# A two-layer graph convolution and a mixture of experts: layer 2 in layer 1's form, experts on chosen rows

## What was changed

Layer 2 takes its neighbours as layer 1 does: the output of layer 1 is read back into SBUF, split into three bf16 parts, and the same one-hot matrices and the same lists serve again. In both layers there is one accumulator: it opens with one gathered pair, then takes all ten picked pairs, then the other gathered pairs. The second layer's product with its own rows moves from layer 1's tiles into layer 2's. Normalized rows are written to DRAM (`xnd`); after the search, for each expert a list of its 512 nodes is built with one-hot matmuls, the rows are fetched by indirect DMA, turned, put through the expert, weighted, and added to the output in DRAM by an indirect DMA that accumulates. The diff, cut to its core:

```diff
-UNROLL = 4
-FLYING = 6
-AHEAD = 10
-PEELED = 3 * UNROLL
-MINR = PEELED + UNROLL + 1
-RUN = MAXR + SLOTS + 4
+FLYING = 3
...
+            def gathers(i, j):
+                b, h = j // SUBS, j % SUBS
+                g.wait_ge(S["done"], base_g + i * LAP + (j + 1))
                 g.sem_inc(S["apart_g"], 1)
+                g.wait_ge(S["ready"], base_g + i * LAP + (j + 1))
                 g.sem_inc(S["apart_g"], 1)
+                if h == 0:
+                    g.wait_ge(s_ic[l][b], i * 16 + 16)
+                    g.sem_inc(S["apart_g"], 1)
+                for k in range(PAIR):
+                    g.indirect_dma_start(ring[:, h * PAIR + k, :], None, tables[l],
+                                         bass.IndirectOffsetOnAxis(ic[:, j * PAIR + k:j * PAIR + k + 1], 0))\
+                        .then_inc(s_gather[l][j], 16)
...
+            def pe_pair(k, j):
+                v.wait_ge(S["pairs"], k * PAIRS + (j + 1))
                 if j:
+                    v.wait_ge(S["pa"], k * PAIRS + j)
+                v.tensor_tensor(acc[:, :, :], acc[:, :, :], pp[j % 2][:, :, :], ALU.max).then_inc(S["pa"], 1)
+            def pool_pair(slot, first=None):
+                v.wait_ge(S["ready"], first_pair + slot + (FLYING + 1))
+                v.wait_ge(S["done"], first_pair + slot + SUBS)
+                pair = ring.rearrange("p (h a) d -> p h a d", a=2)[:, bass.ds(slot % SUBS, 1), :, :]\
                     .rearrange("p h a d -> p (h a) d")
                 if first is None:
+                    v.tensor_tensor(acc[:, :, :], acc[:, :, :], pair, ALU.max).then_inc(S["done"], 1)
                 else:
+                    v.scalar_tensor_tensor(acc[:, :, :], carry[:, :].unsqueeze(1).to_broadcast([P, 2, D]), first, pair,
+                                           ALU.min, ALU.max).then_inc(S["done"], 1)
...
-            def one_round(r, side=0, alternating=True):
-                v.wait_ge(S["ready"], r8v + r + 1)
-                v.wait_ge(S["done"], r8v + r + (SLOTS - 1 if alternating else SLOTS))
-                v.tensor_tensor(acc[:, side, :], acc[:, side, :], rings[l][:, bass.ds(r % SLOTS, 1), :].rearrange("p a d -> p (a d)"),
-                                ALU.max).then_inc(S["done"], 1)
-            def rounds(lo, m, first=0):
...
+            def vec_tile(k):
+                q = k % NQ
+                both = v.value_load(both1[0:1, q:q + 1], min_val=MINP // 2 - 2, max_val=NQ * LCAP // 2 * 64)
+                lo, m = both // 64, both % 64
+                if k:
+                    v.wait_ge(S["fin"], k)
+                    v.sem_inc(S["apart_v"], 1)
+                pool_pair(lo, cap[:, q:q + 1])
+                v.wait_ge(S["done"], first_pair + lo + (SUBS + 1))
+                v.sem_inc(S["apart_v"], 1)
+                for j in range(PAIRS):
+                    pe_pair(k, j)
+                    if l and q and j == 4:
+                        add_and_moments(q - 1)
+                    if l and q and j == 6:
+                        normalize(q - 1)
+                v.wait_ge(S["pa"], k * PAIRS + PAIRS)
+                v.sem_inc(S["apart_v"], 1)
+                with v.Fori(1, m + 2) as i:
+                    pool_pair(lo + i)
+                v.wait_ge(S["done"], first_pair + lo + m + (SUBS + 2))
+                v.sem_inc(S["apart_v"], 1)
+                if k:
+                    v.wait_ge(S["aT"], k)
+                if l == 0:
+                    v.tensor_tensor(agg[:, :], acc[:, 0, :], acc[:, 1, :], ALU.max).then_inc(S["fin"], 1)
+                    if q == 0:
+                        v.wait_ge(S["fin"], 1)
+                        cv.link(v.tensor_copy(carry[:, :], agg[:, :]))
                 else:
+                    n = 2 * q
+                    v.tensor_tensor(acc[:, 0, :], acc[:, 0, :], acc[:, 1, :], ALU.max).then_inc(S["merge"], 1)
+                    v.wait_ge(S["merge"], n + 1)
+                    v.tensor_scalar(agg[:, :], acc[:, 0, :], TOP, None, ALU.is_lt).then_inc(S["merge"], 1)
+                    v.wait_ge(S["merge"], n + 2)
+                    v.scalar_tensor_tensor(agg[:, :], acc[:, 0, :], BIG, agg[:, :], ALU.min, ALU.mult)\
+                        .then_inc(S["fin"], 1)
+                    if q == 0:
+                        cv.link(v.tensor_copy(carry[:, :], acc[:, 0, :]))
...
                 v.wait_ge(S["fin"], NQ)
+                v.wait_ge(S["pairs"], NQ * PAIRS)
+                n_high2 = {}
+                for i, (c0, c1) in enumerate(HPARTS):
+                    v.wait_ge(s_hx[i], 32)
+                    for c in range(c0, c1):
+                        cv.link(v.tensor_scalar(hx[0:CN, c, :], hx[0:CN, c, :], TOP, None, ALU.min))
+                        n_high2[c] = cv.do(v.tensor_copy(hot[0:CN, c, 0, :], hx[0:CN, c, :]))
...
+            def pe_tile(k):
+                q = k % NQ
+                pairs(k, (0, 1))
+                neighbours(k - 1)
+                pairs(k, (2,))
+                neighbours_product(k - 1, (0, 1))
+                pairs(k, (3,))
+                neighbours_product(k - 1, (2, 3))
+                pairs(k, (4, 5, 6))
+                if l:
+                    turn_rows(q - 1)
+                pairs(k, (7,))
+                if l:
+                    logits(q - 1)
+                own(k)
...
+                def middle2(c):
+                    b = banks2[c % 3]
+                    if c >= 3:
+                        after(t, ca, n_low2[c - 3])
+                    after(t, cv, n_high2[c])
+                    ct.do(t.matmul(b[0:CN, :], ident[0:CN, 0:CN], hx[0:CN, c, :], start=True, stop=False))
+                    after(a, ct, ct.do(t.matmul(b[0:CN, :], nident[0:CN, 0:CN], hot[0:CN, c, 0, :], start=False, stop=True)))
+                    n_mid2[c] = ca.do(a.activation(hot[0:CN, c, 1, :], b[0:CN, :], ACT.Copy))
+                def low2(c):
+                    b = banks2[c % 3]
+                    after(t, ca, n_mid2[c])
+                    ct.do(t.matmul(b[0:CN, :], ident[0:CN, 0:CN], hx[0:CN, c, :], start=True, stop=False))
+                    ct.do(t.matmul(b[0:CN, :], nident[0:CN, 0:CN], hot[0:CN, c, 0, :], start=False, stop=False))
+                    after(a, ct, ct.do(t.matmul(b[0:CN, :], nident[0:CN, 0:CN], hot[0:CN, c, 1, :], start=False, stop=True)))
+                    n_low2[c] = ca.do(a.activation(hot[0:CN, c, 2, :], b[0:CN, :], ACT.Copy))
+                t.wait_ge(S["h"], NQ)
+                middle2(0)
+                middle2(1)
+                for c in range(NC):
+                    low2(c)
+                    if c + 2 < NC:
+                        middle2(c + 2)
+                    if 1 <= c < 9:
+                        after(t, ca, n_low2[c - 1])
+                        pairs(NQ, (c - 1,))
+                after(t, ca, n_low2[NC - 1])
...
+        def build_list(e):
+            cv.do(v.tensor_tensor(listed[e % 2], vals[:, :, e, :].unsqueeze(3).to_broadcast([P, NQ, 7, 4]),
+                                  inblock[:, :, e, :].unsqueeze(2).to_broadcast([P, NQ, 7, 4]), ALU.mult))
+            n_listed[e] = cv.do(v.tensor_tensor(oned[e % 2], lane[:, :, e:e + 1].to_broadcast([P, NQ, P]),
+                                                lanes.unsqueeze(1).to_broadcast([P, NQ, P]), ALU.is_equal))
+        def sum_list(e):
+            after(t, cv, n_listed[e])
+            if e >= 2:
+                after(t, cv, n_read[e - 2])
+            if e == 1:
+                after(t, ca, n_b1c)
+            for q in range(NQ):
+                n_list[e] = ct.do(t.matmul(sums[e % 2], oned[e % 2][:, q, :],
+                                           listed[e % 2][:, q, :, :].rearrange("p v b -> p (v b)"),
+                                           start=q == 0, stop=q == NQ - 1))
+        def read_list(e):
+            m = fetched[:, e % 2, :]
+            after(v, ct, n_list[e])
+            n_read[e] = cv.link(v.tensor_copy(m, sums[e % 2]))
+            cv.do(v.scalar_tensor_tensor(slot_of[:, e, :], m[:, 4:8], float(P), m[:, 0:4], ALU.mult, ALU.add))
+            cv.do(v.scalar_tensor_tensor(node_of[:, e, :], m[:, 8:12], 32.0, m[:, 12:16], ALU.mult, ALU.add))
+            cv.link(v.tensor_tensor(weight_of[:, e, :], m[:, 16:20], m[:, 20:24], ALU.add))
+            n_lists_of[e] = cv.do(v.tensor_tensor(weight_of[:, e, :], weight_of[:, e, :], m[:, 24:28], ALU.add))
...
+        def turn(e):
+            t.wait_ge(s_rowsin[e % 2], 64 * (e // 2) + 64)
+            for b in range(4):
+                if 4 * e + b >= 2:
+                    t.wait_ge(S["xte"], 4 * e + b - 1)
+                four((pt0, pt1)[b % 2], rows_e[e % 2][:, b, :], "xt")
+        def up(e):
+            t.wait_ge(s_w1[e], 16)
+            t.wait_ge(S["xte"], 4 * e + 4)
+            if e:
+                t.wait_ge(S["ge"], 2 * e)
+            for f in range(FC):
+                for c in range(C):
+                    ins = t.matmul(pp[0][:, f, :], w1s[:, e, c, f * P:f * P + P], rowsT[e % 2][:, c, :],
```

(184 more changed lines are left out.)

829 lines of the change are left out of this document (207 added, 622 removed).

## The computation

```python
N, D, E, F, CAP = 1250, 512, 8, 256, 512

def graph_conv_max(x, src, dst, W_rel, b, W_root):
    agg = segment_max(x[src], dst, num_segments=N)       # maximum over a node's neighbours
    agg = where(isfinite(agg), agg, 0.0)
    return agg @ W_rel.T + b + x @ W_root.T

h = relu(graph_conv_max(layernorm(x), src, dst, W1_rel, b1, W1_root))
x = x + relu(graph_conv_max(h, src, dst, W2_rel, b2, W2_root))

y = layernorm(x)
probs = softmax(y @ Wr, axis=0)                          # over the nodes, one column per expert
vals, idx = top_k(probs.T, 512)                          # every expert chooses 512 nodes
hid = gelu(einsum('ecd,edf->ecf', y[idx], W1) + fb1[:, None, :])
out_e = einsum('ecf,efd->ecd', hid, W2) + fb2[:, None, :]
x = x + zeros.at[idx].add(vals[..., None] * out_e)
```

## Baseline

| | before |
|---|---|
| median of 3 runs | 1070.59 us (1063.98 to 1074.89) |
| the profiled execution: its time | 1072.27 us |
| its span in the trace | 1070.2 us |
| PE (TensorE matmul) busy | 771.8 us, 72% |
| DVE (VectorE) busy | 715.8 us, 67% |
| POOL (GpSimd) busy | 633.3 us, 59% |
| ACT (ScalarE) busy | 269.5 us, 25% |
| granted TensorE clock, mean | 0.877 |
| preparation ends, first gather of layer 1 | about 139 us |
| last tile of layer 1 closed | about 480 us |
| last tile of layer 2 closed | about 968 us |
| search ends, weighted sum begins | about 1021 us |

### Profiler output for the unedited kernel

One profiled execution on the slowest core, in us unless ns is written; L12 is line 12 of the kernel. 1 busy time (PEld: TensorE's weight loads), 2 busy tenths in 40 slices (PEclk: granted clock), 3 DMA queues, 4 the chain that ended last, 5 costly groups with the idle time before them and its releaser, 6 DMA issues.

```text
span 1070.2 us, 12509 instructions
## 1 busy us (share of the span) xinstructions
PE 771.8 (72%) x2339; PEld 358.1 (33%) x2358; DVE 715.8 (67%) x1428; ACT 269.5 (25%) x436; POOL 633.3 (59%) x627
## 2 busy tenths in 40 slices
PE   0148158888877877853059999978779696966997
PEld 0134113433333423321024444434334342423443
DVE  4749957777677667752576666574747575645978
ACT  0274252332132312101012222222222121222331
POOL 5650366556664676564777777677777777770013
PEclk9769579999999988977569999989898897996989
DMA  5840566666766675568778887888888787885297
GB/s 135 287 128 2 203 183 195 187 207 204 209 179 187 192 235 164 166 202 281 206 199 238 253 295 226 248 248 261 255 235 271 221 276 226 257 251 185 70 391 300
DMA packets 114788, 231.65 MB, mean 216 GB/s; under 512 B 53596, under 2 KB 58080, under 8 KB 111255
## 3 DMA queue, kind: packets, MB, share of 16 engines
q0 software_dynamic: 46304, 149.99, 46.7%
q1 hardware_dynamic: 54346, 38.56, 12.1%
q10 hardware_dynamic: 14092, 42.57, 10.9%
HBM read 196.18 MB, written 37.49 MB: 218 GB/s over the span
## 4 chain that ended last, share of the span: by engine, by line
DMA 29%; DVE 24%; issue 16%; PE 16%; POOL 8%; ACT 3%; POOLq 2%; DVEq 2%; SPq 1%; ACTq 0%; PEld 0%
DMA mem<-tab,ic 25%; POOL mem L884 7%; PE pp L1243 6%; PE prow L1159 3%; DVE weights L951 3%; DVE mem L1589 2%; DVE acc L940 2%; DVE acc L1004 2%; PE pl L1174 2%; PE prow L1144 2%; DVE mem L1441 2%; DVE mem L608 1%; DVE weights L953 1%; POOLq L881 1%; DVE acc L989 1%
## 5 line engine op out<-in xcount | busy, mean ns | idle before, releaser
L884 POOL DMA_INDIRECT mem<-tab,ic x524 | 552.2, 1054 | 259.1 <-issue 167.2
L1004 DVE TENSOR_TENSOR acc<-acc,mem 128x512 f32<-128x512 f32 x338 | 226.0, 693 | 168.2 <-SPq L845 153.8
L1194 PE MATMUL pp<-weights,xnT 128*128 128x512 f32 x320 | 156.2, 633 | 0.0
L940 DVE TENSOR_TENSOR acc<-acc,pp 128x1024 f32<-128x1024 f32 x90 | 109.7, 1219 | 69.2 <-PE pp L1243 67.5
L1212 PE MATMUL pp<-weights,mem 128*128 128x512 f32 x320 | 142.4, 592 | 0.0
L1243 PE MATMUL pp<-weights,LT 128*128 128x512 bf16 x290 | 77.6, 410 | 50.2 <-DVE acc L942 17.4
L951 DVE TENSOR_TENSOR weights<-weights,mem 128x1024 f32<-128x1024 f32 x83 | 101.5, 1222 | 9.8 <-SPq L845 5.5
L1243 PE MATMUL pp<-weights,slots 128*128 128x512 bf16 x291 | 74.0, 392 | 32.3 <-DVE acc L940 22.1
L1159 PE MATMUL prow<-weights,aggT 128*128 128x512 f32 x152 | 86.7, 713 | 7.2 <-ACT aggT L1350 6.5
L1194 PEld LDWEIGHTS pp<-weights,xnT 128*128 128x128 f32 x320 | 60.4, 199 | 72.2 <-issue 72.2
L1212 PEld LDWEIGHTS pp<-weights,mem 128*128 128x128 f32 x320 | 59.9, 190 | 71.2 <-issue 71.2
(11 more groups left out here) (342 smaller groups left out, 898.0 us busy)
## 6 DMA issues: line engine op xcount, KB each, us to landing
yd<-mem ACTq DMA_DIRECT2D x18, 1024.0 KB, 5.5
weights<-yd SPq DMA_DIRECT2D x9, 2048.0 KB, 13.5
mem<-tab,ic POOLq DMA_INDIRECT x524, 3.9
weights<-in_L_ffn_W SPq DMA_DIRECT2D x9, 512.0 KB
weights<-in_L_ffn_W ACTq DMA_DIRECT2D x7, 512.0 KB
LT<-ttd ACTq DMA_DIRECT2D x5, 640.0 KB, 6.4
slots<-ttd ACTq DMA_DIRECT2D x5, 640.0 KB, 6.2
ic<-idxf SPq DMA_DIRECT2D x175, 1.0 KB
```

The lines of the kernel that those rows point to most:

```text
L884: g.indirect_dma_start(rings[l][:, j, :], None, table, bass.IndirectOffsetOnAxis(ic[:, j:j + 1], 0)).then_inc(s_gather[j], 16)
L940: v.tensor_tensor(acc[:, :, :], acc[:, :, :], pp[j % 2][:, :, :], ALU.max).then_inc(S["pa"], 1)
L1004: v.tensor_tensor(acc[:, side, :], acc[:, side, :], rings[l][:, bass.ds(r % SLOTS, 1), :].rearrange("p a d -> p (a d)"), ALU.max).then_inc ...
L1194: ins = t.matmul(ph[w % 2].rearrange("p (e f) -> p e f", e=2), xnT[:, c, :], w1s[:, 2 * w:2 * w + 2, c, :], start=False, stop=c == C - 1)
```

## Expected

Layer-1 tiles were bound by TensorE's pace over picked pairs, then VectorE alone over gathered ones; experts stood uncovered at the end. Minus 70 in layer 2, minus 20 in tails and preparation, plus 175 at the end: 1,150 us, between 1,080 and 1,215.

## Measured

Slower: a run takes 24.5% more time than it did.

The changed kernel takes 1330.03 us (median of 10 runs, 1326.31 to 1331.83) against 1067.45 us before: 1.2448 times as long, 95% interval 1.2413 to 1.2482, or 263 us more. The span of its profile is 1334.0 us.

What follows compares the result with a forecast made beforehand.

Steps and rivals of the forecast that it cites:

- the end: After layer 2's last tile: experts 190 us and lists with the last add 35 us replace 49 us of weighting, plus 175 us.
- tails and preparation: Tails and preparation of the kernel, not itemized further: minus 20 us.
- The experts lose their cover: Behind the choice of rows: expert matmuls no longer run under gathers, about 24 us an expert, 190 us in all.
- A layer-1 tile takes 33 us: Layer 1: 21 us of picked pairs with products between, 11 us of gathered pairs, 1 us of closing; about 34 us before.
- the term of the gathered pairs: Layer-1 tile: VectorE alone takes some nine gathered pairs at 1.22 us each, 11 us.
- With one accumulator they stop overlapping: Layer-1 tile: TensorE (26 us busy) and VectorE (23 us) no longer run side by side; picked pairs first, then gathered.
- Layer 2 ends near 900 us instead of 968: Layer 2: a tile takes about 39 us instead of 48, after some 35 us of table work; minus 70 us.
- Reloading and splitting the table costs 35 us: Start of layer 2: reloading and splitting the table adds some 35 us before its tiles.
- The way to the other side: Both layers: TensorE and VectorE overlap across tiles, tiles 30 us, an expert 19 us, end near 1,010 us; chance of faster 0.17.

## Review

### Why the prediction was wrong: the direction and the experts held, the tiles did not

The change made the kernel 263 us slower (1067 to 1330 us), through two causes. Behind the search for the rows, the experts now take 210 us where a weighted sum took 49, 161 us more; leaving the eight experts out made the kernel 184 us faster. And VectorE takes all picked pairs of a tile and then all gathered ones: putting back the alternation alone, with everything else of the change kept, gave 144 us (1330 to 1186 us), and putting the new order alone into layer 1 of the old kernel cost 109 us (1067 to 1176 us). The two causes add up to more than the loss because the rest of the change gains: with the pairs alternating and two accumulators, layer 1 is 15 us and layer 2 39 us shorter than before.

The forecast was 1,150 us, 180 us too low. It gave layer 1 no change (measured 55 us more), the way from there to the end of layer 2 a gain of 70 us (measured 50 us more), the end 175 us more (measured 161), and tails and preparation a gain of 20 us (measured 3). So the direction held, and the two layers hold nearly the whole of the miss.

- **The experts lose their cover, 190 us for them and 35 us for lists and the last add: right.** 210 us were measured against 225 forecast, and 24 us an expert as forecast (rows fetched for one expert and the next land 24.4 us apart). In 3.6 of these 24 us TensorE waited for rows whose fetch stood behind GpSimd's four adds (21.5 us over six experts), and it ran more slowly after each wait; moving the fetch ahead of the adds took 33 us off the whole.
- **A layer-1 tile takes 33 us, about the 34 us that it averaged before: the step that failed.** It measured 40.5 us (364.9 over nine tiles). The sum was 21 us of picked pairs, 11 us of gathered ones at VectorE's 1.22 us, and 1 us of closing. By VectorE's busy time and the idle time before it, the nine tiles took 22.6 us of picked pairs, 17.0 us of gathered ones and 0.9 us of closing each. So the term of the gathered pairs was mis-sized: it holds VectorE's own work and no wait. Of the 6 us that it lacks, 3.1 are waits for gathers that have not landed (5 in a late tile): the ring holds six pairs, GpSimd stands still for 13 us of a late tile while it is full, and what the ring does not hold comes at GpSimd's 2.9 to 3.4 us a pair. Another 1.7 us are maxima that wait for the maximum before, mostly 0.19 us each, and 0.9 us come from 9.7 gathered pairs a tile instead of nine. And 33 us was held against the 34 us of a tile that still had the second layer's product in it; with that product gone and the pairs alternating (two accumulators) a tile takes 32.7 us. Against that kernel, VectorE in layer 1 waits 85.8 us for picked pairs instead of 47.0, and 23.2 us for gathers instead of 3.4.
- **"With one accumulator they stop overlapping": the loss of overlap was right, its cause was not.** With one accumulator and the pairs alternating the kernel took 1186 us, as with two (1184 us). TensorE and VectorE stop working side by side because of the order in which VectorE takes the two kinds.
- **Layer 2 ends near 900 us instead of 968: wrong, and for the most part by the same step.** It ended at 1073 us. Its tile took 50.3 us (452.8 over nine) instead of 39, in place of 48.4 before. Of the 11.3 us that were missed, 7.5 are the layer-1 tile's; what moments and logits add to it, forecast at 6 us, was 9.8. The forecast gain was there but hidden: with the pairs alternating and two accumulators, layer 2 takes 396 us against 435 before. That is still 44 us a tile; the moments and the normalization stand between picked pairs, and TensorE waits for them (12 us in one such tile).
- **Reloading and splitting the table costs 35 us: right.** The stretch from the last tile of layer 1 to the first of layer 2 went from 53.0 to 85.8 us, 33 more. In it GpSimd issues ten gathers of rows of x (530 to 543 us) and only then the ten scatters of the table (544 to 556 us); what that order costs was not run.
- **Tails and preparation gain 20 us: a term without a reason, and it did not come.** The start became 0.8 us shorter, and the search behind the last tile 2 us (53 to 51 us).
- **The way to the other side, tiles of 30 us in both layers and an expert in 19 us: the tiles did not exist in this order.** Even with the alternation back they took 32.7 and 44.0 us. The expert's 19 us were there: 18.5 us with the rows fetched earlier.
- What stays open: how much of the order's cost is the lower clock. Filling TensorE's waits in layer 1 raised its mean granted clock there from 0.79 to 0.92 and gave 6 us, but 2.9 us of idle time remained before the picked matmuls and they ran slowly again; the slow records of the nine tiles add up to an estimate of 23 us, of the 70 us by which layer 1 is longer than with the pairs alternating. Nor was a ring deep enough for all the gathered pairs of a tile run with the new order, so how much of the loss such a ring would give back isn't shown.

### What to carry to other kernels

When two producers feed one consumer, the order in which the consumer takes from them can decide whether they work at the same time. Here, taken by kinds, each producer ran until its buffer was full and then stood still for the rest of the other's half; the busy times stayed nearly the same while a layer-1 tile grew by a quarter (32.7 to 40.5 us) or, in the old kernel, by a third (34.4 to 45.6 us). Price such a half at the slower of consumer and producer, beyond what the buffer holds. Work that is cut to less than half (265 to 126 us of the experts' matmuls) but moved out from under a longer stage costs its full length: compare it with the stretch that it leaves, not with its own time before.

### What the runs showed of the hardware

- One accumulator or two, with the pairs alternating, made no difference: 1185.66 and 1183.91 us. A maximum of 128x1024 took 1.22 us from PSUM and from SBUF alike, and one that waits for the maximum before it started 0.19 us later.
- A gather's issue mostly took 1.11 us while VectorE ran maxima of two SBUF inputs back to back (466.4 to 473.2 us), and 0.95 us while it took picked pairs from PSUM (485.9 to 495.6 us). The Trainium skill, page "SBUF — State Buffer", section "SBUF: two separate sides", has it that a VectorE operation with two SBUF inputs and a GpSimd operation that reads SBUF exclude each other for a whole instruction. The trace agrees in the direction only: 0.16 us more, beside maxima of 1.23 us.
- An indirect DMA that adds into DRAM took GpSimd 1.57 us to issue, a fetch of the same size 0.95 us.
- After 16.26 us of idle time, four transposes and 2.44 us more of idle time TensorE worked at the lower of its two levels: its granted clock was 0.50 (1.2 GHz) from 485.0 to 487.6 us, where six picked matmuls took 2.74 us. It was 1.00 (2.4 GHz) from 490.2 to 491.6 us, when it had worked without a break since 484.9 us, and there six took 1.46 us. The Trainium skill, page "TensorE: Matmul & The Clock Gate", section "Wait — 56ns, not 53.3ns?", gives 426.7 and 215.7 ns from start to start for 512 columns, a difference of 211 ns. The trace agrees: the two sixes differ by 1.28 us, or 213 ns a matmul.
